# A 16-bit quantised feed-forward layer: rounding by writing integers, products in fp16 parts, stages written out with turns one step deeper

### What does this kernel compute?

```python
def act_qdq(x):
    scale = jnp.maximum(jnp.max(jnp.abs(x)) / qmax, 1e-12)     # qmax = 32767
    return jnp.clip(jnp.round(x / scale), -qmax - 1.0, qmax) * scale

def fixed_qdq_u16(x):
    scale = 1.0 / 65536.0
    return jnp.clip(jnp.round(x / scale), 0.0, 65535.0) * scale
...
x = act_qdq(x)                                   # x: the layer norm, 4096 tokens x 128
up = act_qdq(x @ lpbq_dequant(w_up).T)           # 384 wide
gate = act_qdq(x @ lpbq_dequant(w_gate).T)
sig = fixed_qdq_u16(jax.nn.sigmoid(gate))
gate = act_qdq(gate * sig)
o = act_qdq(gate * up)
return o @ lpbq_dequant(w_down).T
...
x = x + _L1_ffn_ref(_layernorm(x, axis=-1), L1_ffn_w_gate, L1_ffn_w_up, L1_ffn_w_down)
```

### Which lines change?

All of it is in `ffn1`. A value is rounded by writing it to a 16-bit integer tile (32-bit for the sigmoid) in place of the two passes, and the products read the integers. x becomes the sum of two fp16 parts, the up and gate weights (times 256) too, and each of those products is three fp16 matmuls in place of one fp32 matmul. The maximum of x is taken from the normalised rows, not from the transposed copy. The rounding of `up` moves from the sigmoid stage to the end of that stage and into the next. The maxima of up and gate are taken over three blocks at once. The loops are written out, and in most stages a turn's next step is issued one turn behind, with two buffers; in the last stage rounding, down product and residual share one sequence of turns on ScalarE and VectorE.

```diff
@@ -11,7 +11,8 @@
-F32, BF16, F16, I32, U8 = (mybir.dt.float32, mybir.dt.bfloat16, mybir.dt.float16, mybir.dt.int32, mybir.dt.uint8)
+F32, BF16, F16 = mybir.dt.float32, mybir.dt.bfloat16, mybir.dt.float16
+I32, I16, U8 = mybir.dt.int32, mybir.dt.int16, mybir.dt.uint8
@@ -1342,272 +1346,286 @@
-        XT = sb("XT", [D, B * S])
-        xn = sb("xn", [S, QUAD, D])
-        up = c.arena[:, 0:CH * B * S].rearrange("p (c t) -> p c t", c=CH)
-        gate = c.wide[:, :].rearrange("p (c t) -> p c t", c=CH)
+        store = sb("store", [128, CH * B * S // 2])
+        XT = store[:, 0:B * S]
+        XT16 = XT.bitcast(F16).rearrange("d (t k n) -> d t k n", t=TURNS, k=2)
+        u16 = store[:, :].bitcast(I16).rearrange("p (t c n) -> p t c n", t=TURNS, c=CH)
+        xn, x16 = sb("xn", [S, 2, QUAD, D]), sb("x16", [D, 2, TOK], I16)
+        by_turn = lambda ap: ap.rearrange("p (c t n) -> p t c n", c=CH, t=TURNS)
+        up, gate = by_turn(c.arena[:, 0:CH * B * S]), by_turn(c.wide[:, :])
-        WQ = sb("WQ", [128, 3 * CH * 128])
-        WT = sb("WT", [128, 3, CH, 128])
+        WQ, W16 = sb("WQ", [128, 36, 32]), sb("W16", [128, 36, 32], I16)
+        WT, WT_down = sb("WT", [128, 2, 2, CH, 128], F16), sb("WT_down", [128, CH, 128])
-        sig = sb("sig", [128, 2, CH, TOK])
+        g16 = sb("g16", [128, 2, CH, TOK], I16)
+        late = store[:, CH * B * S // 4:]
+        sig = late.rearrange("p (k c n) -> p k c n", k=2, c=CH)
+        s32 = late.bitcast(I32).rearrange("p (k c n) -> p k c n", k=2, c=CH)
-        tops = sb("tops", [128, 5, 2 * CH * TURNS])
+        tops = sb("tops", [128, 5, TURNS])
+        carried = sb("carried", [128, 4])
-        w_quantised, w_turned, wt_made = sem("w_quantised"), sem("w_turned"), sem("wt_made")
...
         @block.scalar
         def _(act):
             rstd_on_scalar(c, act, shifted, rooted)
...
+            for t in range(TURNS):
+                act.wait_ge(turned, t + 1)
+                nc.scalar.activation(XT[:, t * TOK:(t + 1) * TOK], c.bank[t % 2][:, :], ACT.Copy).then_inc(xt_made, 1)
+            def x_part(t):
+                act.wait_ge(x16_made, t + 1)
+                nc.scalar.activation(XT16[:, t, 0, :], x16[:, t % 2, :], ACT.Copy).then_inc(x_high, 1)
+            for k in range(2):
                 act.wait_ge(w_turned, k + 1)
...
+                nc.scalar.activation(WT[:, k, 0, :, :], c.bank[2 + k][:, 0:CH * 128].rearrange("p (c o) -> p c o", c=CH),
+                                     ACT.Copy, scale=W_UP).then_inc(wt_high, 1)
+            x_part(0)
+            x_part(1)
+            act.wait_ge(w_turned, 3)
+            nc.scalar.activation(WT_down[:, :, :], c.bank[4][:, 0:CH * 128].rearrange("p (c o) -> p c o", c=CH), ACT.Copy
+                                 ).then_inc(wt_down_made, 1)
+            for t in range(TURNS):
                 for k in range(2 * CH):
...
+                    act.wait_ge(multiplied, t * 2 * CH + k + 1)
+                    nc.scalar.activation(BOTH[k // CH][1][:, t, k % CH, :], c.bank[2 + k][:, :], ACT.Copy, scale=1 / W_UP
+                                         ).then_inc(stored, 1)
+                    if k == CH and runs(t + 2):
+                        x_part(t + 2)
             act.wait_ge(scales_ready, 1)
...
+            for s in range(TURNS + 1):
+                t = s - 1
+                if runs(t):
+                    act.wait_ge(g16_made, t + 1)
+                    if t >= 2:
+                        act.wait_ge(gs_made, t - 1)
+                    nc.scalar.activation(sig[:, t % 2, :, :], g16[:, t % 2, :, :], ACT.Sigmoid, scale=scale[:, GATE:GATE + 1]
+                                         ).then_inc(sig_made, 1)
+                if runs(s):
+                    if s >= 2:
+                        act.wait_ge(gs_made, s - 1)
+                    nc.scalar.activation(g16[:, s % 2, :, :], gate[:, s, :, :], ACT.Copy, scale=inv[:, GATE:GATE + 1]
+                                         ).then_inc(g16_made, 1)
+                if runs(t):
+                    act.wait_ge(sig_made, t + 1)
+                    nc.scalar.activation(s32[:, t % 2, 0:2, :], sig[:, t % 2, 0:2, :], ACT.Copy, scale=65536.0
+                                         ).then_inc(s32_made, 1)
+            for t in range(2):
+                nc.scalar.activation(u16[:, t, :, :], up[:, t, :, :], ACT.Copy, scale=inv[:, UP:UP + 1]).then_inc(u16_made, 1)
+            act.wait_ge(scales_ready, 2)
+            for t in range(TURNS):
+                if t >= 2:
+                    act.wait_ge(o_made, t - 1)
+                nc.scalar.activation(g16[:, t % 2, :, :], gate[:, t, :, :], ACT.Copy, scale=inv[:, GS:GS + 1]
+                                     ).then_inc(gs16_made, 1)
+                if runs(t + 2):
+                    nc.scalar.activation(u16[:, t + 2, :, :], up[:, t + 2, :, :], ACT.Copy, scale=inv[:, UP:UP + 1]
+                                         ).then_inc(u16_made, 1)
+            act.wait_ge(scales_ready, 3)
+            for s in range(TURNS + 2):
+                if runs(s):
+                    nc.scalar.activation(gate[:, s, :, :], gate[:, s, :, :], ACT.Copy, scale=inv[:, O:O + 1], bias=ROUND
+                                         ).then_inc(o_lifted, 1)
+                t = s - 2
+                if runs(t):
+                    act.wait_ge(down_done, t + 1)
+                    if t >= 2:
+                        act.wait_ge(y_turned, t - 1)
+                    nc.scalar.activation(yT[:, t % 2, :], c.bank[t % 2][:, :], ACT.Copy, scale=scale[:, O:O + 1]
+                                         ).then_inc(yT_made, 1)
         @block.vector
         def _(dve):
...
+            v = nc.vector
+            link = Chain(dve, chain_sem).link
             rstd_on_vector(c, dve, shifted, rooted)
...
+            def greatest(who, t, src, axis, done):
+                v.tensor_reduce(tops[:, who, t:t + 1], src, axis, ALU.max, apply_absolute_value=True).then_inc(done, 1)
+            def find_scales(first, last, carried, k, meanwhile=lambda: None):
+                v.reduce_max(top[:, first:last], tops[:, first:last, :], AX.X).then_inc(top_ready, 1)
                 meanwhile()
                 dve.wait_ge(top_spread, k + 1)
                 s = scale[:, first:last]
...
+                link(v.tensor_tensor(s, tops_all[:, first:last], carried, ALU.mult))
+                link(v.tensor_scalar(s, s, 1 / QMAX, 1e-12, ALU.mult, ALU.max))
+                link(v.reciprocal(inv[:, first:last], s))
+                link(v.tensor_tensor(inv[:, first:last], inv[:, first:last], carried, ALU.mult))
+            def quantise_weights():
+                dve.wait_ge(c.w1_sem, 48)
+                spread = lambda ap: ap[:, :].unsqueeze(2).broadcast_to([128, 36, 32])
+                link(v.tensor_reduce(block_max[:, :], W, AX.X, ALU.max, apply_absolute_value=True))
+                link(v.tensor_scalar(block_max[:, :], block_max[:, :], 1 / 7.0, 1e-12, ALU.mult, ALU.max))
+                link(v.reciprocal(block_inv[:, :], block_max[:, :]))
+                link(v.tensor_tensor(W16[:, :, :], W, spread(block_inv), ALU.mult))
+                v.tensor_tensor(WQ[:, :, :], W16[:, :, :], spread(block_max), ALU.mult).then_inc(w_quantised, 1)
+            def x_part(t):
+                if t >= 2:
+                    dve.wait_ge(x_high, t - 1)
+                    dve.wait_ge(x_low, t - 1)
+                v.tensor_scalar(x16[:, t % 2, :], XT[:, t * TOK:(t + 1) * TOK], inv[:, X0:X0 + 1], None, ALU.mult
+                                ).then_inc(x16_made, 1)
+            def x_rest(t):
+                dve.wait_ge(x_high, t + 1)
+                v.tensor_tensor(XT16[:, t, 1, :], x16[:, t % 2, :], XT16[:, t, 0, :], ALU.subtract).then_inc(x_low, 1)
+            for t in range(TURNS + 1):
+                if runs(t):
+                    if t >= 2:
+                        dve.wait_ge(turned, t - 1)
+                        dve.wait_ge(x_topped, t - 1)
+                    for b in range(QUAD):
+                        at = t * QUAD + b
+                        v.tensor_scalar(xn[:, t % 2, b, :], c.X[:, at, :], c.stat[:, at:at + 1, 0], c.rstd[:, at:at + 1],
+                                        ALU.subtract, ALU.mult).then_inc(normed, 1)
+                if runs(t - 1):
+                    dve.wait_ge(normed, t * QUAD)
+                    greatest(X0, t - 1, xn[:, (t - 1) % 2, :, :], AX.XY, x_topped)
+            link(v.memset(carried[:, :], 1.0))
+            dve.wait_ge(x_topped, TURNS)
+            find_scales(X0, X0 + 1, carried[:, 0:1], 0, quantise_weights)
+            dve.wait_ge(xt_made, TURNS)
+            x_part(0)
+            x_part(1)
+            for k in range(2):
+                dve.wait_ge(wt_high, k + 1)
+                v.scalar_tensor_tensor(out=WT[:, k, 1, :, :].rearrange("p c o -> p (c o)"), in0=c.bank[2 + k][:, 0:CH * 128],
+                                       scalar=W_UP, in1=WT[:, k, 0, :, :].rearrange("p c o -> p (c o)"),
```

(161 more changed lines are left out.)

108 lines of the change are left out of this document (6 added, 102 removed).

### What does the profiler show before the change?

How to read it: one execution, slowest core, us unless ns; L and a number is a source line. 1 busy time by engine, 2 the same in 40 slices (tenths; PEclk the granted TensorE clock), 3 DMA queues, 4 the chain that set the end, 5 groups by cost and what they waited for, 6 DMA issues and landing times. The chain is left out here.

```text
span 2184.2 us, 48647 instructions
## 1 busy us (share of the span) xinstructions
PE 1624.9 (74%) x16958; PEld 1031.7 (47%) x16958; DVE 1578.0 (72%) x3639; ACT 1191.6 (55%) x2291; POOL 230.7 (11%) x176
## 2 busy tenths in 40 slices
PE   3675999999999774800599987998409938999556
PEld 2453655555555452300356654665308825666323
DVE  6867777777777655788677767997629967666678
ACT  1345555555555332592377765776308935666376
POOL 4503000000000000000000000000565630000000
PEclk8776999999999785855799987999559979999855
DMA  6249400000000110000100300000012230000000
GB/s 231 64 90 194 69 1 0 0 0 0 0 0 0 32 41 0 0 0 0 41 16 11 88 2 2 2 2 3 31 58 67 80 110 11 11 11 7 1 11 29
DMA packets 75006, 72.05 MB, mean 33 GB/s; under 512 B 8588, under 2 KB 65806, under 8 KB 74327
## 3 DMA queue, kind: packets, MB, share of 16 engines
q1 hardware_dynamic: 70007, 57.39, 11.0%
q0 software_dynamic: 4544, 8.47, 1.2%
q10 hardware_dynamic: 288, 3.93, 0.4%
HBM read 42.04 MB, written 28.64 MB: 32 GB/s over the span
## 5 line engine op out<-in xcount | busy, mean ns | idle before, releaser
L902 PE MATMUL banks<-E_XT,arena 128*128 (+1 forms) x1536 | 376.8, 382 | 10.9 <-ACTq L830 10.9
L840 ACT ACTIVATE E_H<-E_h 128x512 f16<-128x512 f32 x256 | 161.2, 630 | 258.2 <-DVE E_h L874 256.7
L866 DVE SCALAR_TENSOR_TENSOR E_H<-E_h,E_H 128x512 f16<-128x512 f32 x256 | 186.9, 730 | 134.6 <-ACT E_H L840 134.6
L922 PEld LDWEIGHTS banks<-arena,E_H 128*128 128x128 f16 x3072 | 179.0, 98 | 114.2 <-DVE E_H L866 86.0
L922 PE MATMUL banks<-arena,E_H 128*128 128x128 f16 x3072 | 215.5, 220 | 22.9 <-DVE E_H L866 19.4
L902 PEld LDWEIGHTS banks<-E_XT,arena 128*128 128x128 f16 x1536 | 140.8, 98 | 134.6 <-ACTq L830 11.0
L1943 DVE TENSOR_REDUCE X_neg_max<-banks 128x8 f32<-128x960 f32 x128 | 148.0, 1156 | 46.6 <-PE banks L2117 46.2
L874 DVE SCALAR_TENSOR_TENSOR E_h<-banks,E_act_out 128x512 f32<-128x512 f32 x256 | 174.8, 683 | 7.1 <-PE banks L902 7.1
L849 ACT ACTIVATE E_act_out<-banks 128x512 f32<-128x512 f32 x256 | 148.1, 578 | 0.1
L1598 PE MATMUL banks<-wide,G_WT 128*128 (+1 forms) x48 | 24.0, 644 | 121.1 <-DVE wide L1494 121.1
L1857 ACT ACTIVATE X_PT<-banks 120x1024 f32<-120x1024 f32 x64 | 65.5, 1024 | 56.8 <-PE banks L2136 56.8
(11 more groups left out here) (405 smaller groups left out, 3896.0 us busy)
## 6 DMA issues: line engine op xcount, KB each, us to landing
by_expert<-wide SPq DMA_DIRECT2D x1, 16770.0 KB, 93.5
E_xt<-by_expert SPq DMA_DIRECT2D x39, 130.0 KB, 2.2
wide<-results SPq DMA_DIRECT2D x8, 512.0 KB, 4.9
L_ctxT<-in_ctxT SPq DMA_DIRECT2D x16, 240.0 KB, 2.8
X_ctxT<-in_ctxT SPq DMA_DIRECT2D x16, 240.0 KB, 2.6
X<-in_x SPq DMA_DIRECT2D x4, 512.0 KB, 5.2
arena<-in_L_ffn_w_gate SPq DMA_DIRECT2D x8, 256.0 KB, 2.8
arena<-in_L_ffn_w_up SPq DMA_DIRECT2D x8, 256.0 KB, 3.7
```

What stands on the lines that cost most here:

```text
L840: nc.scalar.activation(H[:, u % 2, 0, :], h[:, u % 2, :], ACT.Copy, scale=H_UP).then_inc(h_high.sem, 1)
L866: nc.vector.scalar_tensor_tensor(out=H[:, u % 2, 1, :], in0=h[:, u % 2, :], scalar=H_UP, in1=H[:, u % 2, 0, :], op0=ALU.mult, op1=ALU.subtract
L902: last = nc.tensor.matmul(bank[:, :], W[:, e, w_part, at:at + 128], XT[:, x_part, bass.ds(turn.i * TOK, TOK)], start=(k == 0), stop=(k == 2))
L922: last = nc.tensor.matmul(c.bank[6 + e % 2][:, b * D:(b + 1) * D], H[:, u % 2, h_part, b * S:(b + 1) * S], W[:, e % E, w_part, D_COLS + f ...
```

### How fast was the old version?

| | |
|---|---|
| time, median of 3 runs | 2192.84 us (2187.91 to 2204.16) |
| the profiled execution: its own time, its span | 2186.03 us, 2184.2 us |
| busy over the span | TensorE 74%, VectorE 72%, ScalarE 55%, GpSimd 11% |
| mean granted clock of TensorE | 0.846 |

### What was expected?

The prediction took the layer's seven stages as a chain without overlap, so stage losses shorten the program; 11 + 5.5 + 8 + 24 + 16 = 64.5 us less gives 2128 us, range 2115 to 2145.

### Faster or slower?

The kernel now needs 3.0% less time.

| | before | after |
|---|---|---|
| time, median | 2191.94 us (4 runs) | 2128.53 us (4 runs, 2120.37 to 2131.44) |
| the profiled execution: its own time, its span | 2186.03, 2184.2 us | 2120.37, 2118.3 us |
| mean granted clock of TensorE | 0.846 | 0.848 |

The ratio is 0.9704, with a 95% interval of 0.9678 to 0.973: 3% faster. The prediction was 2128 us.

What follows compares the result with a forecast made beforehand.

Steps and rivals of the forecast that it cites:

- The stages follow one another: The layer's seven stages, 238 us of the span, each wait for a scale without overlap; what one loses the program loses.
- Sigmoid stage: Sigmoid stage: a loop between ScalarE and VectorE of 4.4 to 4.6 us a turn; about 41 in place of 64.7, 24 less.
- five operations of VectorE: Sigmoid stage before the change: VectorE does five operations a turn, about 7 us.
- Product of gate and up: Gate times up: 5.6 us a turn become 3.45 with overlap; about 30 us in place of 46, 16 less.
- Products: Products with up and gate: VectorE becomes the limit in place of TensorE; near 38 us in place of 46, 8 less.
- The term for the x parts: Products stage: VectorE's work on the x parts takes about 1.1 us a turn.
- Three fp16 matmuls: Products stage: three fp16 passes take about 0.65 to 0.75 us, against 0.86 us a product at the high clock.
- Normalising: Normalise stage: the reduce no longer waits 1.43 us for the transposed copy; 25.4 becomes about 14.5, 11 us less.
- The weights and x: Before the first product: two passes of 0.76 us go and only two turns of x plus some rests stand; 5 to 6 less.
- Down stage: Down stage: after its first turns it follows TensorE at 3.0 us a turn, which stays; 0 gained, plus or minus 3.
- The total: Whole kernel: 64.5 us less, 2128 us; faster by over 1% at 0.95.
- The strongest way to the other side: Integer-operand passes at twice these durations would take 86 us, giving 2214 us; slower by over 1% was given 0.02.

### Why was the prediction right, and where its steps missed?

**The main cause.** Rounding a value by writing it to an integer tile took the clipping passes off VectorE in the two longest stages. With the two-pass fp32 rounding put back there, and the rest as changed but for the order within a turn, the sigmoid and the product stage took 95.5 us together in place of 69.8, and the median of the kernel was 21.1 us longer; before the change the two stages took 110.8. So 25.7 of the 41.0 us that these stages gave, and of the 72.0 of the whole layer, come from the integers. Writing the hardware loops out in the kernel before, without the increments beside their waits and with nothing else changed, made these two stages 10.8 us shorter; 4.5 us remain for the changed order and whatever else differs.

**The stages follow one another, and what they lose the program loses.** Right in kind. In the profiles the layer, from first row to last, took 165.7 us in place of 237.7.

**Sigmoid stage: a loop of ScalarE's rounding, its part of the sigmoid rounding, and VectorE's product, 4.4 to 4.6 us a turn.** Right in mechanism; a turn took 4.35 us. The timeline of ScalarE in the changed kernel shows the loop:

```profile
917.16 1.58 ACT L1434 ACTIVATE G_g<-wide,G_inv 128x1536 int16<-128x1536 f32 x1 [0.36 <-DVE wide L1551]
918.64 1.04 ACT L1438 ACTIVATE G_store<-G_store 128x1024 int32<-128x1024 f32 x1
919.59 1.56 ACT L1429 ACTIVATE G_store<-G_g,G_scale 128x1536 f32<-128x1536 int16 x1
921.51 1.57 ACT L1434 ACTIVATE G_g<-wide,G_inv 128x1536 int16<-128x1536 f32 x1 [0.36 <-DVE wide L1551]
```

The rounding of gate has two buffers, and waits until VectorE's product has read the one that it writes; VectorE's product waits for the rounding of the sigmoid:

```profile
917.04 0.42 DVE L1543 TENSOR_SCALAR G_store<-G_store 128x512 int32<-128x512 f32 x1
917.38 1.75 DVE L1471 TENSOR_REDUCE G_tops<-wide 128x1 f32<-128x1536 f32 x1
919.71 1.76 DVE L1551 SCALAR_TENSOR_TENSOR wide<-G_store,G_g 128x1536 f32<-128x1536 int32 x1 [0.59 <-ACT G_store L1438]
```

Both engines have idle time in every turn (0.36 and 0.59 us), so neither is the limit by itself; the ring through both is. No run tried a third buffer.

The prediction took five operations of VectorE, about 7 us a turn, as what set this stage before. That reading missed six table loads of 1.28 us on ScalarE, two for each pass of the hardware loop of two turns. In one such pass (14.67 us) ScalarE was busy for 14.55 us and VectorE for 13.37, and VectorE waited 0.43 us for ScalarE. So ScalarE with its loads was the limit there, by a little. Three lines of that pass, ScalarE and then VectorE of the kernel before:

```profile
945.45 1.28 ACT L1415 ACT_TABLE_LOAD   x1
...
949.80 1.28 ACT L1428 ACT_TABLE_LOAD   x1
...
954.22 0.96 DVE L1528 TENSOR_SCALAR G_sig<-G_sig 128x1536 f32<-128x1536 f32 x1 [0.43 <-ACT G_sig L1415]
```

Written out, one load is left. The Trainium skill, in "ScalarE: Activation LUTs", section "Table sets: the hidden batching unit", says that cheap functions such as copy stand in every set. The trace agrees for the changed kernel: after the one load the copies and sigmoids of the stage take turns without another. In the loop before, one of the two loads of each pass stood ahead of a copy all the same. With the loops alone written out two turns took 13.40 us, with one load in the stage and VectorE without a gap. The loads by themselves cost about 0.43 us of a pass, an estimate from VectorE's wait; the rest of the 1.27 us is VectorE's own gaps in the loop.

**Product of gate and up: 3.45 us a turn, about 30 us.** Right: 3.33 us a turn and 29.6 us, with VectorE without a gap from the second product on. That the maximum comes one turn behind had no part in it: with it right behind its product the stage took 29.4 us.

**Products: TensorE gives way as the limit to VectorE, about 38 us.** Right in mechanism, a term mis-sized. The stage took 36.0 us. With single fp32 matmuls in place of the three fp16 ones it took 45.5 us with TensorE busy throughout. The term for the x parts was 1.1 us a turn and measured 0.72:

```profile
879.19 0.47 DVE L1496 TENSOR_SCALAR G_x<-G_store,G_inv 128x512 int16<-128x512 f32 x1
879.58 1.74 DVE L1471 TENSOR_REDUCE G_tops<-arena 128x1 f32<-128x1536 f32 x1
881.25 0.41 DVE L1501 TENSOR_TENSOR G_store<-G_x,G_store 128x512 f16<-128x512 int16 x1
881.58 1.74 DVE L1471 TENSOR_REDUCE G_tops<-wide 128x1 f32<-128x1536 f32 x1
883.24 0.47 DVE L1496 TENSOR_SCALAR G_x<-G_store,G_inv 128x512 int16<-128x512 f32 x1
```

From one line to the next they advance 0.39 and 0.33 us, the two reduces 1.67 and 1.66, and the turn is 4.05 us; the last two turns have no x parts. Three fp16 matmuls were estimated at 0.65 to 0.75 us. In the last turn, with a granted clock of 1.00, ScalarE's copies of the products follow one another at 0.65 us, and in the first, at 0.50, at 1.28. So TensorE needs about 3.9 us a turn at the high clock (2.4 GHz; an estimate, six times 0.65) and is only just behind VectorE as the limit. That the reduces are now two of 1.75 us and not six of 0.69 counts here, as VectorE is the limit: about 0.8 us a turn, an estimate from these durations that no run tested. The rest of x has only 16-bit operands and takes 0.41 us for 512 columns, while the product with fp32 output takes 1.75 us for 1536, or 0.58 for each 512. The Trainium skill, in "VectorE: DVE Perf Modes", section "The perf-mode tier table", gives `tensor_tensor` twice the rate for bf16 in SBUF as for fp32; the trace agrees in direction, for a mix of int16 and fp16.

**Normalising: the maximum no longer waits for the transposed copy because it is taken from the rows.** The size was right (11.2 us), the reason only half. (Its turn of 1.75 us was the sum of 1.05 and 0.62, which is 1.67; 1.82 was measured.) In the kernel before, the rows alone brought the stage from 25.4 to 18.1 us. But in the changed kernel the old source costs only 1.0 us (15.2), because the next turn's rows, in a second buffer, fill the wait. And the rows in their own turn, with the second buffer and no loop, take 14.1, the same as one turn behind. Once there are two buffers and no loop, either the new source or the new order cures the wait, and their gains do not add up. In the kernel before, the new source gave 7.3 of the 11.2 us.

**The weights and x.** Right: 8.5 us up to the first product in place of 14.5.

**Down stage: no change.** This step missed: 31.9 us in place of 35.2. The prediction weighed only the steady turns, 3.0 us before and after. Most of the gain lies at the start. Before, VectorE did all eight clipping passes before it added the first residual, 13.3 us after the first rounding; now it adds it after the third, 10.6 us after the first rounding. With the loops alone written out this stage took 34.3 us and the first residual still came after 13.2. No run put the old order back alone. The stage took 34.3 to 36.9 us in the three kernels with the old form of it and 31.6 to 32.5 in the five with the new one.

One line of the kernel before (the first residual; the first rounding began at 1042.21) and two of the changed one (first rounding at 977.07):

```profile
1055.51 0.69 DVE L1560 TENSOR_TENSOR X<-X,banks 128x512 f32 x1
```

```profile
981.60 1.23 DVE L1572 TENSOR_SCALAR wide<-wide 128x1536 f32<-128x1536 f32 x1 [0.24 <-ACT wide L1454]
987.67 0.69 DVE L1578 TENSOR_TENSOR X<-X,banks 128x512 f32<-128x512 f32 x1 [4.84 <-PE banks L1626]
```

**The total: 2128 us forecast, 2128.53 measured, in part by two errors against each other.** That the figure came out within 1 us is luck. The layer gained 72.0 us where the sum was 64.5. In the profiled executions the span shrank by only 65.9, and the median by 63.4. The largest part of the difference lies in the attention layer ahead, whose code is the same: 98.4 us before, 103.7 after. With the same 36 matmuls, a turn of it took 9.1 us where the granted clock was 1.00 (2.4 GHz) and 13.2 where its mean over the turn was 0.61, both in the kernel before. It took 9.8 to 10.2 us at a mean of 0.83 in the changed kernel, and 13.3 at 0.50 (1.2 GHz) in the one with single fp32 matmuls. Two stretches of 15 us show the difference, first in the kernel before and then in the changed one (us, TensorE busy, its weight loads, VectorE, ScalarE, GpSimd, granted clock, DMA share, GB/s):

```profile
795.00:810.00 15.00, 11.67 (x46) 8.26 (x47) 7.83 (x21) 3.29 (x11) 0.00 (x0) 0.66 0.11 33
810.00:825.00 15.00, 9.88 (x59) 6.70 (x57) 7.22 (x18) 5.99 (x21) 0.00 (x0) 0.98 0.05 16
```

```profile
795.00:810.00 15.00, 12.48 (x44) 8.66 (x42) 7.03 (x18) 3.89 (x12) 0.00 (x0) 0.53 0.10 33
810.00:825.00 15.00, 12.41 (x44) 8.89 (x44) 4.60 (x11) 4.10 (x14) 0.00 (x0) 0.61 0.05 16
```

The granted clock was 0.98 against 0.61 in the second stretch, and TensorE started 59 matmuls against 44. One profile of each kernel gave 98.4, 100.1 and 97.9 us in the three that keep the old form of the quantised layer, and 103.7 to 107.7 in the five that have the new one. That is no overlap, yet the layer runs first and cannot wait for what comes after it. Nor does its own start decide: it began at 741.13 us both in the kernel before with its loops written out and in the changed kernel with single fp32 matmuls, and took 100.1 and 105.8 us. What ties its clock to the later code was not found, and with one profile of each kernel chance is not ruled out; it stays open.

The strongest way to the other side was that passes with integers take twice as long. The trace excludes it: they took 1748 to 1757 ns on VectorE and 1561 to 1573 on ScalarE, against 1758 and 1564 for fp32.

### What carries over to other kernels?

When an engine's passes fill a stage, count the passes that only round or clip and see whether a write to an integer tile can do them: here each cost what a copy costs, and the clipping passes went. A wait between two engines can be cured by another source or by placing the next turn's work in it. In the changed kernel either was enough (14.1 and 15.2 us, 14.2 with both). When two engines hand a turn back and forth, add up the ring through both, since it can be longer than the work of either (4.35 us here, with 3.76 on VectorE and 3.99 on ScalarE).

### What did the runs show of the hardware that was not expected?

- The same three VectorE passes, chained, took 5.61 us a turn in a hardware loop and 4.84 us written out; the loop, with the increments beside its waits, cost about 0.77 us a turn.
- A hardware loop that holds a copy and a sigmoid on ScalarE loaded tables twice in each pass, six loads of 1.28 us in all; the same operations written out needed one.
- A subtraction on VectorE with int16 and fp16 operands and fp16 result took 0.41 us for 512 columns, less than the 0.47 us of the fp32-to-int16 scaling of as many.
- A layer whose code and input are the same took from 97.9 to 107.7 us over eight kernels. Its turns took 9.1 us at a granted clock of 1.00 and 13.3 at 0.50, with TensorE busy for 6.1 and 11.4 us.
